# Attention steps of a one-core language-model tower written out straight instead of in an engine loop

## The diff under test

`over_steps` writes all 41 steps straight. With no loop register, every `At` has `it=None`: the values of the waits and the addresses are constants, SyncE fixes no values in registers, and `apart` writes an ordinary wait. The order of the work in each step, the buffers and the expert stage stay. `UNROLL` is still the default argument of `At`.

```diff
 FIRST, LAST = -4, NG + 4
-LOOP0, UNROLL = 7, 3
-TRIPS = (NG - 4 - LOOP0) // UNROLL
+UNROLL = 3
...
 def over_steps(eng, step):
 
-    for s in range(FIRST, LOOP0):
-        step(At(None, s))
-    with eng.Fori(0, TRIPS) as it:
-        for j in range(UNROLL):
-            step(At(it, LOOP0 + j))
-    for s in range(LOOP0 + UNROLL * TRIPS, LAST + 1):
+    for s in range(FIRST, LAST + 1):
         step(At(None, s))
```

## What the kernel has to compute

```python
emb = jnp.einsum('bstp,tpd->bsd', turns[input_ids][..., None] ** jnp.arange(5), poly_coeffs) + pos_table[:s]
h = layernorm(emb) * ln_gamma + ln_beta                      # (64, 128, 192)
# attention
q1, k1, v1 = _qkv(_layernorm(h), W_qkv1); q2, k2, v2 = _qkv(_layernorm(h), W_qkv2)
attn1 = softmax(einsum('bhnd,bhmd->bhnm', q1, k1) * scale); attn2 = softmax(einsum(..., q2, k2) * scale)
out = einsum('bhnm,bhmd->bhnd', attn1 - lam * attn2, v1)
h = h + (out * rsqrt(mean(out * out) + EPS) * norm_w) @ W_proj + b_proj
# experts
top = argmax(_layernorm(h) @ Wg + bg)
y = einsum('nbth,nhe->nbte', gelu(_layernorm(h) @ W1[n] + b1[n]), W2[n]) + b2[n]
h = h + einsum('nbte,btn->bte', y, one_hot(top, 4))
```

## Where the time went without the edit

| | |
|---|---|
| time, median of 3 | 1085.64 us (1084.09 to 1090.13) |
| the profiled execution's own time | 1087.53 us, span 1085.6 us |
| busy: PE, DVE, ACT, POOL | 85%, 71%, 60%, 53% of the span |
| chain that ended last | PE 45%, issue 15%, DVE 14%, POOL 12%, DMA 5%, SPq 4% |
| mean granted TensorE clock | 0.944 |

### Its profile

The page is one execution under the profiler, slowest core; times in us unless marked ns, Lnnn a source line. Parts: engine busy times, 40 slices in busy tenths (PEclk is TensorE's granted clock), DMA queues, the critical chain, the costliest instruction groups (busy, mean ns, idle before and its releaser), DMA issues.

```text
span 1085.6 us, 36049 instructions
## 1 busy us (share of the span) xinstructions
PE 925.4 (85%) x11098; PEld 659.7 (61%) x11099; DVE 771.7 (71%) x2255; ACT 654.3 (60%) x1409; POOL 575.6 (53%) x994
## 2 busy tenths in 40 slices
PE   0669999997998989989899899997525999999995
PEld 0445666665665656656566566664224877788884
DVE  2367888896887878878688688886266666666663
ACT  0326787785776767767577677765462444444441
POOL 6844666775776667767577576524150223322232
PEclk9869999998999989999899999999766999999998
DMA  3356546654664546645466464666313222222220
GB/s 77 60 94 122 99 102 130 108 103 88 126 121 99 106 93 133 113 101 104 91 121 127 92 112 100 136 119 161 97 46 137 92 90 89 86 83 79 87 90 9
DMA packets 158833, 109.14 MB, mean 101 GB/s; under 512 B 18420, under 2 KB 148326, under 8 KB 158710
## 3 DMA queue, kind: packets, MB, share of 16 engines
q1 hardware_dynamic: 147394, 86.26, 38.9%
q0 software_dynamic: 9504, 19.68, 6.0%
q10 hardware_dynamic: 1812, 1.44, 0.4%
HBM read 59.91 MB, written 47.20 MB: 99 GB/s over the span
## 4 chain that ended last, share of the span: by engine, by line
PE 45%; issue 15%; DVE 14%; POOL 12%; DMA 5%; SPq 4%; ACT 2%; DVEq 1%; POOLq 0%; ACTq 0%
PE misc L714 6%; PE s_bank L839 6%; PE o_bank L851 5%; PE misc L851 5%; POOL routed L559 4%; PE o_bank L801 4%; DMA Qs_all<-nmT 3%; PE t_bank L785 3%; PE s_bank L772 3%; PE t_bank L839 3%; PE misc L839 3%; DVE nm L1115 3%; PE misc L730 2%; SPq L429 2%; POOL rs L504 2%
## 5 line engine op out<-in xcount | busy, mean ns | idle before, releaser
L904 ACT ACTIVATE probs<-t_bank 128x512 f32<-128x512 f32 x384 | 228.3, 595 | 167.8 <-PE t_bank L785 164.7
L1115 DVE TENSOR_REDUCE nm<-s_bank 128x4 f16<-128x512 f32 x384 | 260.7, 680 | 56.8 <-PE s_bank L772 56.5
L785 PE MATMUL t_bank<-Qs_all,Ks_all 128*128 128x256 f16 x768 | 149.7, 277 | 33.5 <-DMA Qs_all<-nmT 28.5
L772 PE MATMUL s_bank<-Ks_all,Qs_all 128*128 128x128 f16 x1536 | 153.4, 224 | 24.8 <-issue 18.0
L632 POOL DMA_INDIRECT out_dram<-xn,tokens x70 | 72.7, 1039 | 187.2 <-DVE xn L1363 175.9
L801 PE MATMUL o_bank<-probs,Vx 128*17 128x128 f32 x3072 | 160.8, 282 | 0.0
L714 PE MATMUL misc<-xT,wqkv 128*128 128x256 f16 x960 | 147.5, 290 | 8.9 <-DVE qkl L1247 6.4
L772 PEld LDWEIGHTS s_bank<-Ks_all,Qs_all 128*128 128x128 f16 x1536 | 109.5, 100 | 46.7 <-issue 34.0
L714 PEld LDWEIGHTS misc<-xT,wqkv 128*128 128x128 f16 x960 | 83.8, 102 | 53.1 <-issue 28.3
L801 PEld LDWEIGHTS o_bank<-probs,Vx 128*17 128x17 f32 x3072 | 51.2, 95 | 83.2 <-issue 74.8
L862 ACT ACTIVATE xT<-misc 128x768 f16<-128x768 f16 x50 | 40.6, 811 | 89.9 <-PE misc L670 62.5
(11 more groups left out here) (177 smaller groups left out, 1928.2 us busy)
## 6 DMA issues: line engine op xcount, KB each, us to landing
Qs_all<-qk_dram SPq DMA_DIRECT2D x192, 96.0 KB
Ks_all<-qk_dram SPq DMA_DIRECT2D x192, 96.0 KB
row<-routed SPq DMA_DIRECT2D x35, 400.0 KB, 3.0
qk_dram<-qkh SPq DMA_DIRECT2D x32, 256.0 KB
qk_dram<-qkl SPq DMA_DIRECT2D x32, 256.0 KB
qk_dram<-qkh SPq DMA_DIRECT2D x32, 128.0 KB, 2.1
qk_dram<-qkl SPq DMA_DIRECT2D x32, 128.0 KB, 2.2
hb<-in_L_ffn_W_dram SPq DMA_DIRECT2D x1, 2304.0 KB, 21.6
```

What stands on the lines that cost most here:

```text
L772: mm = pe.matmul(s_bank[k % 2][:, (2 * a + pp) * P:(2 * a + pp) * P + P], Qs[c][:, p, a, b * P:b * P + P], Ks[c][:, p, b * P:b * P + P], s ...
L785: mm = pe.matmul(t_bank[k % TBANKS][:, pp * 2 * P:(pp + 1) * 2 * P], Ks[c][:, p, b * P:b * P + P], Qs[c][:, p, :, b * P:b * P + P], start= ...
L904: nc.scalar.activation(probs[k % 4][:, :], t_bank[k % TBANKS][:, :], ACT.Exp, scale=SCALE)\
L1115: V.tensor_reduce(nm[at.par(off)][:, b, :, 2 * cc:2 * cc + 2], s_bank[k % 2][:, :].rearrange("n (a p m) -> n a p m", a=2, p=2), AX.X, ALU. ...
```

## Expected

The prediction took TensorE to set the pace of the attention stage, busy 66.16 of 69.00 us; six turns of 5.2 us, 31 us, off 1085.6 gave about 1054 us. It predicted 1053 us, range 1041 to 1069.

## Timing with the edit

Change in run time: -3.1%.

The straight kernel takes 1053.26 us (median of 4 runs, 1051.8 to 1054.59) against 1085.59 us before: a ratio of 0.9686, 95% interval 0.9665 to 0.9707, or 32.3 us less. The profiled execution took 1054.59 us, with a span of 1052.7 us and a mean granted TensorE clock of 0.961 (0.944 before).

A forecast was written before the change was run, and what follows sets the result against it.

The forecast's parts named there:

- A straight step and a step inside a trip are equally fast: Attention stage, TensorE: straight stretch and inside of the first trip both start 12.7 matmuls per us, despite register waits and addresses.
- SyncE's registers: Attention steps on SyncE: constant waits in place of register ones may give a little; no size was given.
- A turn costs 5.2 us, and there are six: Attention loop: a trip takes 68.4 us against 63.2 at the straight rate; removing six turns saves 31 us.
- A gap, then a stretch at the lower clock: Attention loop turns: the chain gaps 1.36 to 3.42 us, then five matmuls take 1.25 us instead of 0.72.
- All engines stop together, so nothing hides the gap: Attention loop turns: every engine stops at once, so all 31 us lie on the path that sets the end.
- The longer code is read without gaps: Attention stage: 21 more straight steps are read like those before the loop, without gaps, adding nothing to do.
- the rival of a gap at every one of the 21 steps: Attention stage: longer code arrives too slowly, some 2.3 us a step, 48 us more against 31 less, 1102 us; slower 0.04.
- After the attention the time stands: Behind the attention stage: the time should stay as it was.

## Afterwards

### Why the prediction was right

The main cause: TensorE, which sets the pace of the attention stage, stood still at every turn of its own loop, and then ran at half clock for 3.2 to 6.1 us. Six turns cost 32.3 us in the measured times, 5.4 us each; with the loop put back on TensorE alone the kernel took 1087.6 us, the time of the kernel before, and with it on the four other engines alone 1055.35 us.

- *A straight step and a step inside a trip are equally fast.* Right. Away from the turns (six stretches, 299 us in all) the kernel before started 3888 matmuls, and the straight kernel, in the same stretches, 3828. With the register values of the four other engines kept and TensorE straight the kernel took 1055.35 us, against 1053.26. The words "waits become constants" describe the smaller part of the change; nothing that can be measured was to be had from them, nor from SyncE's registers. A kernel with all 21 steps in a loop that runs once took 1052.52 us, but it shows nothing on this: it executed only 15 instructions more than the straight one, so its values were constants too.
- *A turn costs 5.2 us, and there are six.* Right, and a little small: 31 us were forecast and 32.3 came. The 5.2 us were the difference between a whole trip (68.4 us) and its 804 matmuls at the straight pace (63.2 us). With three turns instead of six the kernel took 1069.35 us, again 5.4 us a turn above the straight one.
- *A gap, then a stretch at the lower clock.* Right. TensorE's six stops before were 2.55 to 3.42 us, 18.0 us in all, and behind each it ran at the lower level for 3.2 to 6.1 us. The stops leave 14.3 of the 32.3 us, and TensorE's busy time was 10.1 us longer before, for the same matmuls. The prediction quoted the gaps of the chain, 1.36 to 3.42 us, of which the shortest stands for a stop of 2.73 us; its sum did not use them.
- *All engines stop together, so nothing hides the gap.* This step missed, though it bore nothing in the sum. The engines did not stop for a common reason. With a loop on TensorE alone, and so no turn on any other engine, TensorE's six stops were there as before (18.7 us in all, against 18.0). At the first turn GpSimd still did 1.20 us of work while TensorE stood; VectorE, ScalarE and GpSimd then waited for results of TensorE. The loops of the other four engines cost together no more than the intervals allow (a ratio of 0.9695 against 0.9686). Each of them has slack to hide a turn, and their turns may be cheap as well: in loops their instruction queue (queue 14) had 7 packets between 195 and 640 us, straight 34. Which of the two it is was not separated. TensorE is the engine with the least slack, so its stops count.
- *The longer code is read without gaps.* Right; the rival of a gap at every one of the 21 steps did not come. The straight kernel has no stop of TensorE of over 1 us without a releaser between 195 and 640 us, and a clock of 1.00 there.
- *After the attention the time stands.* Right within 1 us: 257.7 us from the first expert matmul to the end, 256.9 before.

Why a turn is that dear was not in the prediction. In the expert stage a loop body of four tiles turned with at most 0.39 us of idle time on TensorE and one of eight tiles with 0.40 to 0.47, and in neither did an instruction packet begin in such a stop; a body of twelve tiles stood still for 3.94 us at its turn and was brought in again in its second trip, in nine packets of 16 KB. The attention trip before had nine packets each time too, though its code fills only about seven. So a turn is cheap while the body is still held on the chip after the trip, and dear when it is not. Eight tiles fill about six packets (96 KB) and were held; the attention trip fills about seven (some 110 KB) and twelve tiles about nine (144 KB), and neither was held. The bound for TensorE lies between the first two; the sizes are estimates from counts of packets, good to about one packet. That the stop is the wait for this transfer is the reading that fits all of these runs. At every one of the fifteen turns of the attention loop in the three kernels that have it on TensorE, a packet started within 0.6 us of the start of the stop, took 1.0 to 1.8 us, and TensorE went on 1.5 to 1.9 us after its end; at the twelve-tile turn it was 3.1 us. What TensorE does in the time behind the packet is open. The time of the twelve-tile run (1057.88 us, against 1052.66 for the eight-tile one) agrees with 5.4 us for one such turn, but the intervals of the two overlap.

The Trainium skill, in "Advanced Engine Details and Errata", section "ISA Cache", gives 128 KB for TensorE's instructions, in lines of 16 KB. The packets here are of 16 KB, and the six that were kept fit that size. The attention trip, at about seven, would fit it too and was not kept, so for the length of a loop the measurement decides. The same page, section "Control Flow Timing", gives about 108 ns for a compare-and-branch, which by itself would make six turns under 1 us; the 0.36 us at the short body's turn hold such a branch with room to spare, and the 3 us stops are something else.

### What to carry to other kernels

Price a loop on the engine that sets the pace by its turns: compare work per us inside a trip with work per us over whole trips, multiply the loss by the number of turns, and look at the idle time of that engine rather than at the chain. If a stop of some 3 us stands at the turn and the queue of instruction transfers is busy in every trip, the body is too long to be kept: make it short enough to stay (eight expert tiles, about 96 KB, stayed; three attention steps, some 110 KB, did not) or write it straight. Here the register waits and the loops of the engines with slack could have been left as they were. And before a variant is read, count its instructions: the loop that runs once had lost the very register arithmetic that it was to test.

### What the runs showed of the hardware that was not expected

- Code that runs straight is brought in without any stop, at 46 instruction packets for TensorE in 445 us, but a jump back over about 110 KB (three attention steps) or 144 KB (twelve expert tiles) stops TensorE for 2.4 to 3.9 us.
- The cost does not grow evenly with the body: from four tiles (0.35 to 0.39 us idle) to eight (0.40 to 0.47 us) it hardly changes, and at twelve it is 3.94 us.
- The kernel brings in more code than the body has: nine packets a trip where the same three steps, written straight, need about 6.5.
- The length of a stop follows the instruction packet that begins with it: it ended 1.5 to 1.9 us behind the packet at all fifteen attention turns, with packets of 1.0 to 1.8 us.
- The shortest of the stops at a turn was already enough for the lower clock to follow. In the run with three turns TensorE stood for 2.43 us ahead of 394.34 us; this is 396.3 to 398.3 us of it, busy all the time at a granted clock of 0.50:

```profile
396.30:398.30 2.00, 2.00 (x19) 1.12 (x18) 0.69 (x1) 0.83 (x3) 0.00 (x0) 0.50 0.00 0
```
